# One small GpSimd addition for every second gather instead of every gather

## The chip, the cores and the metric

The kernel runs on one NeuronCore of a Trainium2 chip. The metric is the device time of one execution in microseconds (us); lower is better. The engines are named as the profile names them: PE (TensorE matmuls) and PEld (its weight loads), DVE (VectorE), ACT (ScalarE), POOL (GpSimd) and SP (SyncE, which only issues DMAs here).

## What is computed

Four images of 128 channels and 64 x 64 pixels go through two layers. The first is attention with four heads over all 4096 pixels. The second upsamples nothing here (the features already have the size), computes an offset field with two convolutions, and samples a feature map at the offset positions (a deformable 3 x 3 convolution with 8 groups, so 72 sample positions for each pixel). Cut to what matters:

```python
qkv = einsum('bchw,oc->bohw', group_norm(x), qkv_w) + qkv_b
o = softmax(q @ k.T * scale) @ v                      # 4 heads, 4096 x 4096 scores each
x = einsum('bchw,oc->bohw', o, proj_w) + proj_b + x   # layer 0

om = conv2d(conv2d(concat([x, 2 * feat_s]), W_off), W_om, pad=1) + b_om
offset, mask = om[:, :144], sigmoid(om[:, 144:])      # 8 groups x 9 taps
val = bilinear_gather(feat_s, position + offset) * mask   # four neighbours of each position
out = relu(einsum('bgckhw,ogck->bohw', val, W_dcn) + b_dcn) + x
```

## The kernel before

The 4 x 4096 pixels are worked on in 32 steps of 512 pixels, eight for each image. A step has four tiles of 128 pixels. Each engine has its own program, written out by hand, and the engines meet at semaphores. The order on PE in one step is:

- `queries` (L443), then `scores_for_max` (L454): 64 pairs of matmuls into a ring of two PSUM slots, each pair reduced to row maxima by DVE (L628).
- For each of 32 blocks of keys, `scores` (L479 and L480, eight matmuls) and `weigh` (L491 and L494, sixteen matmuls). Between them ACT takes the exponential of two ring slots (L364). ACT waits for PE's `ring_full` and `p_used`; PE waits for ACT's `ring_free`.
- `project` and `offset_conv` (L502 to L515), from which DVE computes the sample positions of the tiles (`points`, L696 to L712). The last of these writes the indices (L710).
- In between, at four places of the step, `sample_tile` of an earlier tile: DVE weights the gathered patches (L726) and sums them (L729), PE transposes the sums (L526), ACT copies them out of PSUM (L376), PE multiplies with the weights (L531), ACT applies the relu (L381), DVE adds it to the features (L736).

POOL does nothing but the gathers. For each tile it waits until the indices are there (`idx_ready`) and until the tile two before has been summed (`val_ready`, so that one of the two halves of `g` is free). Then comes one addition on one column (L271), which carries the waits, and then 72 indirect DMAs (L297), each of which fetches 128 rows of 256 bytes from the table of patches. Ahead of each of them stands one addition of a 128 x 1 column to itself (L294). It writes its own column of `carrier`, and nobody reads the result; the last one of a tile raises `rested`, which POOL itself waits for before it writes the same columns again. `RUN` and `RESTS` set how many: `RESTS` additions ahead of every `RUN`-th gather.

The gathers of a step run one step and more behind its attention, so after the last attention (step 31) there are still eight tiles to gather and to sample. Before that, each tile's gathers lie beside the attention of a later step.

The names that the steps of the prediction need: L297 the gather, L294 the addition ahead of it, L271 the addition at a tile's start, L364 the exponentials, L454 and L628 the maxima, L531 and L381 the last two steps of a sampled tile.

Of the kernel before, what the change touches and what calls it, by code (L numbers as in the profile page):

```python
# [40 lines left out]
PART_ROWS = ((0, 1, 0, 1), (2, 0))  # L41
QPART_ROWS = ((0, 0, 1, 1), (0, 2))
USES_OM = SUB // 2
RUN, RESTS = 1, 1
STEP_COLS = SUB + 1
assert USES_KV % 2 == 0 and USES_ATT % 2 == 0 and USES_OM % 2 == 0

# [797 lines left out]
```

How the kernel before makes its waits and increments, by code:

```python
        def wait_slot_free(eng, before, k):  # L177
            if positive(before):
                eng.wait_ge(ring_free[k % 2], before)
# [1 line left out]
        def wait_slot_read(eng, before, k):  # L182
            eng.wait_ge(ring_free[k % 2], before + 1)
# [1 line left out]
        def wait_slot_full(eng, before, k):  # L186
            eng.wait_ge(ring_full, before * 2 + (k % 2 + 1))
# [6 lines left out]
            def __call__(self, instruction):  # L195
                instruction.then_inc(self.sem, 1)
                self.n += 1
                self.eng.wait_ge(self.sem, self.first + self.n)
# [22 lines left out]
        @block.sync  # L221
# [4 lines left out]
            def prepare(b):  # L226
                if positive(b):
                    sp.wait_ge(p_used, b * (STEPS_B * KT))
                sp.dma_start(xb.rearrange("p (s n) -> p s n", s=STEPS_B),
                             x[bass.ds(b * STEPS_B, STEPS_B), :, :].rearrange("s c n -> c s n")).then_inc(x_loaded, 16)
                for c in range(USE_K):
                    u, n = USE_GN + c, slice(c * 1024, (c + 1) * 1024)
                    wait_slot_read(sp, before_kv(b, u), u)
                    sp.dma_start(k_parts[:, :, n].rearrange("a c n -> c a n"), k_made).then_inc(k_spilled, 16)
                    sp.wait_ge(k_spilled, b * (16 * USE_K) + 16 * (c + 1))
                    for dst, parts in zip((k1, k2), PART_ROWS):
                        for r, part in enumerate(parts):
                            sp.dma_start(dst[r * HD:(r + 1) * HD, :, n],
# [20 lines left out]
            walk(sp, prepare, step)
            sp.wait_ge(out_stored, 16 * STEPS)
```

## Time and profile before

| | us |
|---|---|
| Time, median of three runs | 19576.68 |
| Lowest and highest run | 19573.92 and 19612.91 |
| The profiled execution, its own time | 19599.16 |
| Its span, first to last instruction | 19597.3 |
| PE busy (matmuls) | 8776.6 |
| POOL busy | 10803.6 |
| DVE busy | 5251.0 |
| ACT busy | 2416.0 |

The profiled execution lies 22.5 us over the median. No engine is busy for more than 55% of the span. A share of busy time is a mean over stretches that are unlike each other, so the rows below are taken from stretches: with gathers, without gathers, and after the last attention. "Idle before" in a row is the time for which the engine had nothing running just ahead of the instruction, with what released it; "issue" means that the profile shows no releaser, and "remote" that it was an update whose instruction the profile doesn't tie to it.

### The profile page before, as it was taken

The page shows a single profiled execution, that of the slowest core. Times are in us where ns is not written, and L with a number is a line of the kernel's source. Part 1 is how long each engine was busy: PE and PEld are TensorE (multiplying, and loading weights), DVE is VectorE, ACT ScalarE, POOL GpSimd, SP SyncE. Part 2 cuts the span into 40 slices and gives each one's busy share as a digit, 9 for nine tenths or more (in the row PEclk, how much of TensorE's full clock was granted, in tenths as well). Part 3 has the DMA queues.
Part 4 walks back from the last instruction along what each step waited for, and adds up shares of the span by engine and source line. Part 5 has one row for each costly group of instructions (what it writes and reads, how often), then busy time and mean ns, then how long its engine had stood idle before and what let it go on. Part 6 is the DMA issues. An engine that isn't in the chain of part 4 may idle for free. (4 is left out here: it accounts for less than half of the span.)

```text
span 19597.3 us, 112464 instructions
## 1 busy us (share of the span) xinstructions
PE 8776.6 (45%) x34962; PEld 2826.8 (14%) x35536; DVE 5251.0 (27%) x5460; ACT 2416.0 (12%) x2844; POOL 10803.6 (55%) x18565
## 2 busy tenths in 40 slices
PE   5444444444344444444444454444444444444420
PEld 1111111111111111111111111111111111111110
DVE  4231222322223212323123231223312233312321
ACT  2111101111011111111111011101111011111000
POOL 0545565555655556554565555565455655555667
PEclk8666666667666666667666666666766666666655
DMA  2211010010100000001000000010100100000101
GB/s 78 57 50 51 16 23 19 19 41 17 22 19 19 18 21 18 20 20 39 21 18 20 20 19 21 16 23 20 41 20 17 22 19 20 18 21 17 22 19 23
DMA packets 474336, 493.92 MB, mean 25 GB/s; under 512 B 165809, under 2 KB 273713, under 8 KB 473649
## 3 DMA queue, kind: packets, MB, share of 16 engines
q0 software_dynamic: 294912, 302.58, 7.5%
q1 hardware_dynamic: 80816, 111.56, 2.1%
q10 hardware_dynamic: 97920, 71.35, 1.2%
q8 instruction: 342, 5.60, 0.1%
q14 instruction: 346, 2.83, 0.0%
HBM read 415.62 MB, written 69.21 MB: 25 GB/s over the span
## 5 line engine op out<-in xcount | busy, mean ns | idle before, releaser
L297 POOL DMA_INDIRECT g<-patches,idx x9216 | 8879.0, 963 | 1837.5 <-issue 1778.1
L271 POOL TENSOR_TENSOR carrier<-carrier 128x1 f32<-128x1 f32 x128 | 25.2, 197 | 6666.2 <-DVE val L729 5986.6
L479 PE MATMUL ring<-q,k 128*128 128x512 bf16 x3618 | 1661.7, 459 | 4345.9 <-ACT p L364 2297.5
L364 ACT ACTIVATE p<-ring 128x1024 f32<-128x1024 f32 x2048 | 2025.0, 1022 | 9248.5 <-remote 6858.9
L628 DVE TENSOR_REDUCE mx<-ring 128x1 f32<-128x1024 f32 x2048 | 2412.4, 1219 | 1553.4 <-PE ring L454 934.9
L454 PE MATMUL ring<-k,q 128*128 128x512 bf16 x4000 | 1809.0, 548 | 2196.2 <-DVE mx L628 1020.8
L480 PE MATMUL ring<-q,k 67*128 67x512 bf16 x4096 | 1883.2, 460 | 951.8 <-ACT p L364 474.1
L494 PE MATMUL ps_l<-p,ones_s 128*32 128x512 f32 x8192 | 1956.7, 656 | 622.9 <-issue 604.3
L294 POOL TENSOR_TENSOR carrier<-carrier 128x1 f32<-128x1 f32 x9216 | 1905.6, 207 | 265.0 <-issue 85.0
L736 DVE TENSOR_TENSOR feat_old<-feat_old,rl 128x128 f32<-128x128 f32 x128 | 36.6, 286 | 5821.8 <-ACT rl L381 5664.7
L650 DVE RECIPROCAL shared<-ps_l 128x512 f32<-128x512 f32 x32 | 107.4, 3357 | 5023.8 <-PE ps_l L494 5023.8
L479 PEld LDWEIGHTS ring<-q,k 128*128 128x128 bf16 x4096 | 442.2, 108 | 6883.4 <-issue 3287.4
L491 PE MATMUL ps_o<-p,v 128*32 128x512 f32 x8192 | 1334.4, 730 | 8.2 <-ACT p L364 8.2
L526 PE MATMUL ps_x<-ident_s,val 128*128 128x128 f32 x1152 | 247.6, 367 | 2011.9 <-DVE val L729 1827.1
L729 DVE TENSOR_REDUCE val<-g 128x1152 f32<-128x4608 f32 x128 | 1009.7, 7888 | 4.4
L376 ACT COPY vt<-ps_x 128x512 f32<-128x512 f32 (+1 forms) x384 | 167.7, 481 | 5891.6 <-PE ps_x L526 5440.4
L454 PEld LDWEIGHTS ring<-k,q 128*128 128x128 bf16 x4096 | 262.5, 106 | 3764.0 <-DVE mx L628 2200.9
L726 DVE TENSOR_TENSOR g<-g,ps_x 128x4608 f32<-128x4608 f32 x128 | 634.0, 4953 | 387.6 <-DMA g<-patches,idx 378.0
L494 PEld LDWEIGHTS ps_l<-p,ones_s 128*32 128x32 f32 x8192 | 423.5, 119 | 2050.7 <-issue 2046.7
L515 PE MATMUL ring<-wom_s,win 128*128 128x216 f32 x2304 | 479.7, 369 | 94.1 <-DVE win L678 48.0
L480 PEld LDWEIGHTS ring<-q,k 67*128 67x128 bf16 x4096 | 452.0, 110 | 437.0 <-issue 209.0
L526 PEld LDWEIGHTS ps_x<-ident_s,val 128*128 128x128 f32 x1152 | 181.1, 184 | 2126.5 <-issue 1369.8
(94 smaller groups left out, 3331.2 us busy)
## 6 DMA issues: line engine op xcount, KB each, us to landing
g<-patches,idx POOLq DMA_INDIRECT x9216
patch_in<-in_fpad ACTq DMA_DIRECT2D x544, 64.0 KB
patches<-patch_out ACTq DMA_DIRECT2D x136, 256.0 KB
k<-k_parts SPq DMA_DIRECT2D x96, 256.0 KB
q<-q_parts SPq DMA_DIRECT2D x192, 128.0 KB
k_parts<-v SPq DMA_DIRECT2D x16, 768.0 KB
q_parts<-p SPq DMA_DIRECT2D x32, 384.0 KB
p<-in_x SPq DMA_DIRECT2D x4, 2048.0 KB, 8.4
```

The costliest lines, as they stand in the source:

```text
L294: last = nc.gpsimd.tensor_tensor(carrier[:, col:col + 1], carrier[:, 0:1], carrier[:, 0:1], ALU.add)
L297: nc.gpsimd.indirect_dma_start(out=g[:, t % 2, j, :], out_offset=None, in_=patches[b], in_offset=bass.IndirectOffsetOnAxis(ap=idx[:, t, j: ...
L364: nc.scalar.activation(p[:, n % 4, :, :], ring[u % 2][:, :, :], ACT.Exp, scale=SCALE)\
L454: last = mm(ring[u % 2][:, i, :], q1[:, h, sub * 128:(sub + 1) * 128], k1[:, h, lo:lo + 512], start=True, stop=True)
L479: mm(ring[u % 2][:, i, :], k1[:, h, n], q1[:, h, :], start=True, stop=False)
L480: last = mm(ring[u % 2][:, i, :], k2[0:67, h, n], q2[:, h, :], start=False, stop=True)
L491: mm(ps_o[h * HD:(h + 1) * HD, :], v[:, kt, h * HD:(h + 1) * HD], p[:, (2 * kt + h // 2) % 4, h % 2, :], start=kt == 0, stop=kt == KT - 1)
L494: last = mm(ps_l[h * HD:(h + 1) * HD, :], ones_s[:, :], p[:, (2 * kt + h // 2) % 4, h % 2, :], start=kt == 0, stop=kt == KT - 1)
L515: last = mm(ring[k % 2][:, i, 0:OMC], lhs, wom_s[:, tap, :], start=tap == 0, stop=tap == TAPS - 1)
L628: V.tensor_reduce(mx[:, n, c:c + 1], ring[u % 2][:, :, :], AX.XY, ALU.max).then_inc(ring_free[u % 2], 1)
L726: then(V.tensor_tensor(patch, patch, w4.unsqueeze(2).to_broadcast([128, SAMPLES * 4, GC]), ALU.mult))
L729: V.tensor_reduce(val[:, :].rearrange("p (j c) -> p j c", c=GC), g[:, t % 2, :, :].rearrange("p j (k c) -> p j c k", c=GC), AX.X, ALU.add)\
```

## The change

One constant: `RUN` goes from 1 to 2.

```diff
-RUN, RESTS = 1, 1
+RUN, RESTS = 2, 1
```

In the loop over the 72 gathers of a tile, `if j % RUN == 0` is then true for every second one, so L294 runs 36 times a tile instead of 72 times (4608 times in all instead of 9216). `carrier` shrinks from 74 columns to 38. `rested` is raised by the addition ahead of gather 70 instead of that ahead of gather 71, and the waits stay what they were. Nothing else is changed on any engine; the gathers and their order are the same.

## Rows read from the trace of the kernel before

**Rows 1.** The page: span, and busy time of each engine.

```profile
span 19597.3 us, 112464 instructions
PE 8776.6 (45%) x34962; PEld 2826.8 (14%) x35536; DVE 5251.0 (27%) x5460; ACT 2416.0 (12%) x2844; POOL 10803.6 (55%) x18565
```

**Rows 2.** Waits over the whole span: who waited for whom, us, times, longest.

```profile
POOL carrier L271 <- DVE val L729: 5986.6, 90, 129.3
...
DVE g L726 <- DMA g<-patches,idx: 378.0, 7, 66.2
```

**Rows 3.** Line L650, once a step: count, duration, first and last start.

```profile
L650 DVE RECIPROCAL shared<-ps_l x32: 3356/3358/3358, 352.8 to 18709.9; 128x512 f32<-128x512 f32 x32
```

**Rows 4.** Stretches: us, busy (x count) of PE, PEld, DVE, ACT, POOL, clock, DMA, GB/s.

```profile
9960.00:10020.00 60.00, 19.58 (x43) 3.58 (x44) 0.00 (x0) 3.07 (x3) 49.55 (x86) 0.59 0.12 24
10020.00:10080.00 60.00, 19.40 (x44) 3.76 (x46) 0.00 (x0) 4.10 (x4) 49.10 (x85) 0.53 0.11 23
...
10260.00:10320.00 60.00, 50.84 (x291) 19.17 (x295) 5.37 (x6) 23.44 (x27) 0.00 (x0) 0.89 0.00 1
```

**Rows 5.** ACT in order of time while POOL gathers: start, us, instruction, idle before.

```profile
10068.07 1.02 ACT L364 ACTIVATE p<-ring 128x1024 f32<-128x1024 f32 x1 [29.42 <-remote]
10073.65 1.02 ACT L364 ACTIVATE p<-ring 128x1024 f32<-128x1024 f32 x1 [4.56 <-remote]
10099.90 1.02 ACT L364 ACTIVATE p<-ring 128x1024 f32<-128x1024 f32 x1 [25.22 <-remote]
```

**Rows 6.** The same line on ACT while POOL does nothing.

```profile
10270.01 1.94 ACT L364 ACTIVATE p<-ring 128x1024 f32<-128x1024 f32 x2 [1.81 <-PE ring L480]
10273.72 1.94 ACT L364 ACTIVATE p<-ring 128x1024 f32<-128x1024 f32 x2 [1.77 <-PE ring L480]
```

**Rows 7.** Stretches for L628 alone: us, DVE busy (x count), clock, DMA, GB/s.

```profile
10392.00:10457.00 65.00, 23.27 (x19) 0.52 0.11 23
10460.00:10501.00 41.00, 40.86 (x35) 0.62 0.00 1
```

**Rows 8.** The page's groups: busy us, mean ns, idle before and its releaser.

```profile
L297 POOL DMA_INDIRECT g<-patches,idx x9216 | 8879.0, 963 | 1837.5 <-issue 1778.1
...
L294 POOL TENSOR_TENSOR carrier<-carrier 128x1 f32<-128x1 f32 x9216 | 1905.6, 207 | 265.0 <-issue 85.0
```

**Rows 9.** POOL in order of time, across the border of two tiles.

```profile
10012.61 0.96 POOL L297 DMA_INDIRECT g<-patches,idx  x1 [0.15 <-issue]
10013.59 0.20 POOL L294 TENSOR_TENSOR carrier<-carrier 128x1 f32<-128x1 f32 x1
10013.95 0.96 POOL L297 DMA_INDIRECT g<-patches,idx  x1 [0.15 <-issue]
10014.91 0.21 POOL L271 TENSOR_TENSOR carrier<-carrier 128x1 f32<-128x1 f32 x1
10015.06 0.20 POOL L294 TENSOR_TENSOR carrier<-carrier 128x1 f32<-128x1 f32 x1
10015.42 0.96 POOL L297 DMA_INDIRECT g<-patches,idx  x1 [0.15 <-issue]
```

**Rows 10.** PE after the last attention: the matmuls of two sampled tiles.

```profile
18877.78 4.21 PE L531 MATMUL ps_x<-vt,wdcn_s 128*128 128x128 f32 x18 [0.54 <-issue]
...
19096.25 4.21 PE L531 MATMUL ps_x<-vt,wdcn_s 128*128 128x128 f32 x18 [0.54 <-issue]
```

**Rows 11.** ACT there: the relu of the same two tiles, which waits for them.

```profile
18906.14 0.37 ACT L381 ACTIVATE rl<-ps_x,cols_s 128x128 f32<-128x128 f32 x1 [28.41 <-remote]
...
19123.06 0.37 ACT L381 ACTIVATE rl<-ps_x,cols_s 128x128 f32<-128x128 f32 x1 [26.86 <-remote]
```

**Rows 12.** Stretches between these, for L297: us, POOL busy (x count), clock, DMA, GB/s.

```profile
18881.60:18906.20 24.60, 15.34 (x16) 0.50 0.11 22
19100.00:19123.00 23.00, 16.62 (x18) 0.50 0.13 24
```

**Rows 13.** Stretches after the last attention, columns as in rows 4.

```profile
19200.00:19300.00 100.00, 6.48 (x27) 5.66 (x27) 14.33 (x6) 1.71 (x4) 83.92 (x146) 0.52 0.12 26
19300.00:19400.00 100.00, 6.00 (x27) 5.29 (x27) 13.47 (x4) 1.71 (x4) 82.11 (x142) 0.52 0.11 23
```

## Prediction

> **What bounds the kernel now.** I read the page's busy times first: no engine passes 55% of the span, so no engine is the bound as a whole [rows 1]. Then the waits: POOL spends 5986.6 us waiting for DVE to sum an older tile, in 90 waits, while DVE waits for gathers seven times and for 378 us in all [rows 2]. So the gathers are early, and by this view alone a faster POOL would only wait longer. The third view turns this over. A step lasts (18709.9 - 352.8) / 31 = 592 us [rows 3]. Within it I put stretches of 60 us with and without gathers side by side. With them (86 POOL instructions, so 43 gathers) PE starts 43 or 44 matmuls. Without them it starts 291 in the same loop [rows 4]. PE therefore runs at 44/291 = 0.15 of its pace while POOL gathers, and the granted clock is 0.53 to 0.59 instead of 0.89, which is too little for a factor of six. ACT shows how it looks from the other side: 31.8 us from one block of keys to the next, with a wait of over 25 us that the profile can't tie to an instruction, against 3.7 us without gathers [rows 5, 6]. The stage of the maxima suffers less: 19 reductions in 65 us against 35 in 41 us, a pace of 0.292 / 0.854 = 0.34 [rows 7].
>
> So a step is a chain of two kinds of time: while POOL gathers, the attention creeps; when POOL is done and waits, the attention runs. The wait of POOL ends when the attention has come to the next sampled tile. What shortens a gather stretch therefore shortens the step, although nobody seems to wait for a gather.
>
> **What the change removes on POOL.** Per tile 36 of 72 additions of L294 go; gathers, waits and DMAs stay. What is one addition worth? A gather takes 0.963 us and an addition 0.207 us [rows 8]; the undisturbed pitch from gather to gather is 13.95 - 12.61 = 1.34 us. The addition starts 0.02 us after the gather ends, and 0.15 us lie between its end and the next gather [rows 9]. The trace of before has no gather right behind a gather, so the saving is bounded from both sides. Upper end: the next gather follows as the addition does now, with hardly a gap, and 1.34 - 0.96 = 0.37 us are saved. Lower end: where two additions stand together, the second one starts 0.15 us after the first [rows 9], so one more costs 0.15 us. Still lower, nothing: if a gather needs 0.37 us from the end of the last one anyway and the addition lies under that. I see no way in which leaving it out lengthens the gather itself, but the trace doesn't exclude it. I take the row nearest to the case, a gather behind any finished POOL instruction: it starts 0.15 us after it. Then the pitch without an addition is 0.96 + 0.15 = 1.11 us, and 0.22 us are saved each time (in between the ends). For a tile that is 36 x 0.22 = 7.9 us of about 96.
>
> **What of it reaches the end.** In a stretch with gathers, 1 us less also takes away the progress that PE made in that us, if PE keeps its pace per us. Four tiles a step: three lie beside the exponentials (loss 0.15, gain 0.85 of each us) and one beside the maxima (gain 0.66): 3 x 0.85 + 0.66 = 3.21. A step gains 7.9 x 3.21 = 25.4 us. The sum runs over the tiles of 30 steps, 762 us. After the last attention come eight tiles in which POOL is busy for 82 to 84% of the time and works through about 72 gathers in 100 us, with PE starting 27 matmuls [rows 13]; there the gathers are the chain, and 8 x 7.9 = 63 us are saved in full. The cover there: the sampling of a tile lies beside the next tile's gathers; its slowest part, the 23 to 24 us ahead of the relu (below), stays hidden with tiles of 88 us. Together 825 us: 19599 - 825 = 18774 for the profiled execution; the median of the runs lies 22.5 us under it, so **18750**.
>
> No wait is added. `rested` comes one gather earlier in a tile and its only waiter is POOL itself at the next tile's start. When tiles are gathered sooner, what is late next is the attention itself, which DVE and then POOL wait for; DMA engines are 0.12 busy in these stretches [rows 4], so gathers that are 9% denser don't fill them.
>
> **Does PE keep its pace?** This is the choice on which the sign hangs, because POOL's addition may be what lets PE through. After the last attention PE has little to do, and the delay shows by itself. The 18 matmuls of L531 end 4.21 us after their start, and the relu that waits for them starts at 18906.14 and 19123.06: 24.2 and 22.6 us later [rows 10, 11]. In the first case 16 gathers started in that time, in the second 18 [rows 12]; POOL paused longer in the first, and the release came no earlier. If release went by POOL's instructions (one addition and one gather each), 18 gathers at the first case's pitch would have taken 27 us. So I take a pace by time, not by gathers or additions. Two cases are thin evidence, and the density of gathers in them differs by a fifth, where the change makes them about 9% denser than now.
>
> The Trainium skill has a rule that speaks against all this: SBUF — State Buffer, section Who interferes with whom, says that PE shares its ports with nobody and that a DMA never contends with a compute engine. Rows 4 disagree as far as PE's pace goes, whatever the path is.
>
> **The rivals.**
> 1. *PE gets its turns per POOL instruction.* For it: in rows 4 PE starts one matmul and one weight load per gather and addition. Then a pair of gathers with three instructions instead of four brings 3/4 of the progress per gather. The progress in the gather stretches of a step is about 3 x 80 x 0.15 + 65 x 0.34 = 58 us (80 us: a tile of 96 us less its first 16, in which PE isn't slow yet; an estimate), of which 53 are in the shortened stretches at an equal pace. At 0.75 / 0.917 = 0.82 of the pace 9.6 us a step are lost: 25.4 - 9.6 = 15.8, times 30 plus 63 is 537 us, so 19040.
> 2. *Only the addition lets PE through.* Half of the additions, half of the progress: 26.5 us a step lost against 25.4, minus 33 us over the steps and plus 63 at the end: 19550, no change that can be told.
> 3. *The denser gathers shut PE out: slower.* The place is the same, PE's releases to ACT and DVE. If the additions keep a path just below full, 9% more gathers in a time can stop PE nearly altogether. It decides from about half of the 53 us on. At three quarters lost a step is 39.8 - 25.4 = 14.4 us longer: 432 - 63 = 369 us, 19945; with all lost 20340. For it: in rows 4 and 7 PE is already at 0.15 and 0.34. Against it: the two relus of rows 11.
> 4. *The addition is free.* A gather starts no sooner without it. Then nothing changes: 19577. Against it: the second addition in rows 9 lengthens the pitch, so POOL's instructions are not hidden behind a floor of 1.34 us.
> 5. *PE's slowness is not the gathers' doing* but lies in what those stretches happen to contain. Then only the last eight tiles gain: 19577 - 63 = 19514. Rows 4 to 6 are the same lines in the same loop, which leaves little for it. The skill's rule on ports, named above, would lead here.
>
> **How the numbers follow.** Forecast (pace by time, 18750): 0.45; its own range goes with the saving, from 0.15 us (a tile 5.4 us: 17.3 x 30 + 43 = 563, so 19014) to 0.37 us (13.3: 42.7 x 30 + 106 = 1388, so 18190). Rival 1 (19040): 0.15. Rival 5 (19514): 0.02. Rivals 2 and 4 (19550 to 19577): 0.10. Rival 3 (19700 to 20340): 0.28, more than the two relus alone would leave it, because so little fixes the pace under denser gathers. A measurement of this kernel can tell about 0.2% from no change. Faster by more: 0.45 + 0.15 + 0.02 = 0.62; within: 0.10; slower: 0.28. The range takes the forecast's from 18300 (the upper end of the saving is the less likely one), and reaches over the rivals up to three quarters of the progress lost, 19950.
>
> **What the profile after would show.** The saving: a pitch of about 1.11 us between a gather and a gather right behind it; 0.96 would be the upper end, 1.34 rival 4. The pace: matmuls in 60 us within a gather stretch, still about 44 (forecast), about 36 (rival 1), about 22 (rival 2), or fewer than 15 (rival 3), and ACT's distance between blocks of keys, now near 32 us, longer in the same measure. The end: eight tiles after the last attention at 93 us each instead of 100. I am wrong if a gather behind a gather takes longer than 0.963 us, or if PE's count per us falls by more than half.

## The result, and the profile after

The changed kernel takes **20141.51 us** (median; 20105.77 to 20174.76) against 19577.27 us for the kernel before in the same session: a ratio of **1.0285**, 95% interval 1.0274 to 1.0297. It is slower by 564 us, where 827 us less was forecast. The profiled execution took 20143.1 us, its span is 20141.3 us, 544.0 us over that of before [rows 1].

The page of after, span and busy time of each engine:

```profile
span 20141.3 us, 107856 instructions
PE 8645.7 (43%) x34962; PEld 2783.5 (14%) x35536; DVE 5229.7 (26%) x5460; ACT 2404.2 (12%) x2844; POOL 9748.6 (48%) x13957
```

POOL has 4608 instructions and 1055 us of work less than in [rows 1], as meant. The waits of after (engine, line, releaser: us, times, longest):

```profile
ACT p L364 <- remote: 7324.4, 423, 52.3
POOL carrier L271 <- DVE val L729: 6707.4, 90, 135.8
...
DVE g L726 <- DMA g<-patches,idx: 296.2, 6, 71.7
```

POOL waits 6707.4 us for DVE instead of 5986.6 [rows 2]. The exponentials' wait that the profile ties to no instruction is now up to 52.3 us long in one piece, where the longest of before was 39.1 us. Line L650 of after, once a step:

```profile
L650 DVE RECIPROCAL shared<-ps_l x32: 3356/3358/3359, 351.4 to 19257.3; 128x512 f32<-128x512 f32 x32
```

A step takes (19257.3 - 351.4) / 31 = 609.9 us, 17.7 more than in [rows 3]; from the last L650 to the end of the span it is 884.0 us, against 887.4 before. So the whole loss lies in the steps, and the end hardly gained.

The page's groups on POOL of after (busy us, mean ns, idle before and its releaser):

```profile
L297 POOL DMA_INDIRECT g<-patches,idx x9216 | 8782.3, 953 | 2740.3 <-issue 2719.8
L271 POOL TENSOR_TENSOR carrier<-carrier 128x1 f32<-128x1 f32 x128 | 24.9, 194 | 7436.3 <-DVE val L729 6707.4
...
L294 POOL TENSOR_TENSOR carrier<-carrier 128x1 f32<-128x1 f32 x4608 | 947.3, 206 | 191.1 <-issue 111.7
```

Gathers and additions with the idle time before them took 8879.0 + 1837.5 + 1905.6 + 265.0 = 12887.1 us before [rows 8] and 8782.3 + 2740.3 + 947.3 + 191.1 = 12661.0 us now. The change saved **226.1 us** of them, where the prediction took 128 x 7.9 = 1011. The additions' groups shrank by 1032.2 us, but the idle time before the gathers grew by 902.8. The span still grew by 544.0, so 226.1 + 544.0 = 770.1 us were added to POOL's time at the start of a tile, 6707.4 - 5986.6 = 720.8 of them waiting for DVE. Where the saving went is seen in POOL's instructions in order of time (start, us, instruction, idle before):

```profile
10238.18 0.20 POOL L294 TENSOR_TENSOR carrier<-carrier 128x1 f32<-128x1 f32 x1
10238.53 0.96 POOL L297 DMA_INDIRECT g<-patches,idx  x1 [0.15 <-issue]
10239.80 0.95 POOL L297 DMA_INDIRECT g<-patches,idx  x1 [0.30 <-issue]
10240.76 0.20 POOL L294 TENSOR_TENSOR carrier<-carrier 128x1 f32<-128x1 f32 x1
10241.12 0.96 POOL L297 DMA_INDIRECT g<-patches,idx  x1 [0.15 <-issue]
```

A gather right behind a gather comes 39.80 - 38.53 = 1.27 us after it, behind 0.30 us in which POOL starts nothing, twice the gap behind an addition. Two gathers take 41.12 - 38.53 = 2.59 us, so the mean pitch is 1.29 us, against 1.34 before [rows 9] and 1.22 in the prediction.

Stretches of after (us, then busy time and count of PE, PEld, DVE, ACT, POOL, granted clock, DMA share, GB/s): 180 us of two tiles' gathers beside the loop of keys, and 30 us of that loop without gathers.

```profile
10198.00:10378.00 180.00, 50.50 (x114) 9.20 (x117) 10.41 (x5) 9.32 (x10) 135.29 (x195) 0.54 0.12 25
10540.00:10570.00 30.00, 29.83 (x192) 9.18 (x195) 0.00 (x0) 15.57 (x17) 0.00 (x0) 1.00 0.00 1
```

The kernel before, the same 180 us of its step:

```profile
9934.00:10114.00 180.00, 61.43 (x180) 12.65 (x182) 7.91 (x4) 13.31 (x13) 149.11 (x257) 0.59 0.12 25
```

PE started 180 matmuls in 180 us before and 114 now. Without gathers it does 192 in 30 us. This count, matmuls in 180 us of gathers beside the loop of keys, is the measure used below. It is rough, for it changes from step to step. The next step of each kernel, before first:

```profile
10535.00:10715.00 180.00, 59.87 (x162) 12.10 (x164) 6.45 (x4) 12.29 (x12) 149.84 (x259) 0.59 0.12 25
10816.00:10996.00 180.00, 49.18 (x114) 9.17 (x116) 10.43 (x5) 10.23 (x10) 135.69 (x195) 0.54 0.12 25
```

Last the end of the program, where only sampling is left: PE's matmuls of one tile, and the relu on ACT that waits for them.

```profile
19334.16 3.80 PE L531 MATMUL ps_x<-vt,wdcn_s 128*128 128x128 f32 x18 [0.54 <-issue]
```

```profile
19378.08 0.37 ACT L381 ACTIVATE rl<-ps_x,cols_s 128x128 f32<-128x128 f32 x1 [43.98 <-remote]
```

The relu starts 40.1 us after the last matmul's recorded end; it was 24.2 and 22.6 us in [rows 10, 11]. These are single tiles. After the last L650 eight relus wait like this in each kernel. ACT's whole idle time before them (us, times, longest; the matmuls' own 4 us are in it), before first:

```profile
ACT rl L381 <- remote: 210.6, 8, 34.7
ACT rl L381 <- remote: 267.9, 8, 44.9
```

So the mean wait grew from 26.3 to 33.5 us, and the tile shown is one of the longest. From the matmuls' recorded end the eight delays were 14.3 to 30.4 us before and are 4.0 to 40.7 us now.

### The profile page after: what moved, and what is told of

It reads as the page before. It is cut to its first block, busy times and chain, and to the rows that moved or that the text cites. A ratio compares the mean times of both kernels' runs of the same rounds, so it can differ in the third digit from the quotient of the medians.

```text
span 20141.3 us, 107856 instructions
## 1 busy us (share of the span) xinstructions
PE 8645.7 (43%) x34962; PEld 2783.5 (14%) x35536; DVE 5229.7 (26%) x5460; ACT 2404.2 (12%) x2844; POOL 9748.6 (48%) x13957
## 3 DMA queue, kind: packets, MB, share of 16 engines
q0 software_dynamic: 294912, 302.58, 7.3%
## 4 chain that ended last, share of the span: by engine, by line
another core or an unknown queue 41%; PE 23%; issue 15%; DVE 12%; POOL 3%; ACT 2%; ACTq 1%; DMA 1%; SPq 0%; DVEq 0%; POOLq 0%
DVE mx L628 6%; PE ring L480 4%; PE ps_l L494 4%; PE ps_o L491 4%; PE ring L479 3%; PE ring L454 3%; POOL g L297 3%; PE ring L515 2%; ACT p L364 1%; DVE g L726 1%; PE ps_x L531 1%; DVE val L729 1%; ACTq L332 1%; DVE shared L650 1%
## 5 line engine op out<-in xcount | busy, mean ns | idle before, releaser
L297 POOL DMA_INDIRECT g<-patches,idx x9216 | 8782.3, 953 | 2740.3 <-issue 2719.8
L271 POOL TENSOR_TENSOR carrier<-carrier 128x1 f32<-128x1 f32 x128 | 24.9, 194 | 7436.3 <-DVE val L729 6707.4
L479 PE MATMUL ring<-q,k 128*128 128x512 bf16 x3618 | 1616.6, 447 | 3936.0 <-issue 2353.7
L628 DVE TENSOR_REDUCE mx<-ring 128x1 f32<-128x1024 f32 x2048 | 2399.2, 1218 | 1834.1 <-remote 1173.0
L454 PE MATMUL ring<-k,q 128*128 128x512 bf16 x4000 | 1763.8, 536 | 2509.6 <-issue 1229.1
L494 PE MATMUL ps_l<-p,ones_s 128*32 128x512 f32 x8192 | 2018.2, 660 | 1195.3 <-issue 1189.7
L480 PE MATMUL ring<-q,k 67*128 67x512 bf16 x4096 | 1826.8, 446 | 1232.7 <-issue 828.9
L650 DVE RECIPROCAL shared<-ps_l 128x512 f32<-128x512 f32 x32 | 107.4, 3357 | 5076.0 <-PE ps_l L494 5076.0
L491 PE MATMUL ps_o<-p,v 128*32 128x512 f32 x8192 | 1290.8, 707 | 6.2 <-ACT p L364 6.2
L294 POOL TENSOR_TENSOR carrier<-carrier 128x1 f32<-128x1 f32 x4608 | 947.3, 206 | 191.1 <-issue 111.7
L515 PEld LDWEIGHTS ring<-wom_s,win 128*128 128x128 f32 x2304 | 452.4, 204 | 170.8 <-issue 158.5
```

Of the source, the lines that this page charges most:

```text
L294: last = nc.gpsimd.tensor_tensor(carrier[:, col:col + 1], carrier[:, 0:1], carrier[:, 0:1], ALU.add)
L297: nc.gpsimd.indirect_dma_start(out=g[:, t % 2, j, :], out_offset=None, in_=patches[b], in_offset=bass.IndirectOffsetOnAxis(ap=idx[:, t, j: ...
L454: last = mm(ring[u % 2][:, i, :], q1[:, h, sub * 128:(sub + 1) * 128], k1[:, h, lo:lo + 512], start=True, stop=True)
L479: mm(ring[u % 2][:, i, :], k1[:, h, n], q1[:, h, :], start=True, stop=False)
L480: last = mm(ring[u % 2][:, i, :], k2[0:67, h, n], q2[:, h, :], start=False, stop=True)
L491: mm(ps_o[h * HD:(h + 1) * HD, :], v[:, kt, h * HD:(h + 1) * HD], p[:, (2 * kt + h // 2) % 4, h % 2, :], start=kt == 0, stop=kt == KT - 1)
```

## The experiments

Three theories were tried first. T1: PE gets its turns with POOL's additions, so their number matters. T2: the density of gathers in time matters, however it is made. T3: one addition behind each gather matters, and a second one is only time. All runs edit the kernel before; its own median in these sessions was 19520 to 19558 us.

**Two additions ahead of each gather.**

```
-RUN, RESTS = 1, 1
+RUN, RESTS = 1, 2
```

> Two additions ahead of every gather (RUN 1, RESTS 2). Theory T1, PE gets its turns with POOL's additions: from the relu's delay after the last attention (18 gathers and 18 additions before, 31 and 15.5 with every second addition) a gather is worth 0.3 turns and an addition 1.7. Two additions then bring 3.7 turns a gather instead of 2, the delay falls from 23 us to about 15 us (10 gathers of 1.48 us), and a step of 592 us to about 573: 18950 us. Theory T2, PE's pace hangs on how dense the gathers stand in time, whatever stands between them: pitch 1.48 instead of 1.33 us, also faster, 18700 to 19200. Theory T3, one addition behind each gather is what matters and a second is only time: 42 us more POOL time a step, 85% of it on the path beside the exponentials: about 20600 us.

Measured: **14347.02 us**, ratio 0.7343 (0.7331 to 0.7356). Every theory missed this size; T3 had the sign wrong as well. POOL in order of time, and a stretch of the loop of keys (columns as above):

```profile
8411.21 0.34 POOL L294 TENSOR_TENSOR carrier<-carrier 128x1 f32<-128x1 f32 x2
8411.70 0.96 POOL L297 DMA_INDIRECT g<-patches,idx  x1 [0.15 <-issue]
8412.69 0.34 POOL L294 TENSOR_TENSOR carrier<-carrier 128x1 f32<-128x1 f32 x2
8413.18 0.96 POOL L297 DMA_INDIRECT g<-patches,idx  x1 [0.15 <-issue]
```

```profile
8411.00:8441.00 30.00, 27.50 (x174) 8.12 (x179) 0.00 (x0) 13.79 (x14) 26.62 (x63) 0.99 0.11 23
```

The pitch is 1.48 us, only 0.14 more than before, and beside these gathers PE starts 174 matmuls in 30 us at a granted clock of 0.99, nearly the 192 without any gather. Creeping is gone. What bounds the kernel now is seen in the waits and in POOL's groups:

```profile
DVE g L726 <- DMA g<-patches,idx: 4930.2, 68, 85.8
```

```profile
L297 POOL DMA_INDIRECT g<-patches,idx x9216 | 8882.3, 964 | 1394.9 <-issue 1246.2
...
L271 POOL TENSOR_TENSOR carrier<-carrier 128x1 f32<-128x1 f32 x128 | 26.8, 209 | 666.1 <-DVE idx L710 663.8
```

DVE waits 4930.2 us for gathers instead of 378.0 [rows 2], and POOL, after 663.8 us until its first indices, waits for nobody. The kernel is now 9216 gathers one after the other.

**Four additions ahead of each gather.** `RUN, RESTS = 1, 4`.

> Four additions ahead of every gather (RUN 1, RESTS 4). T1: 7 turns a gather, the relu's delay about 9 us (5 gathers of 1.77 us); POOL's gathers of a step take 510 us, still under the step; about 555 us a step, 18400 us. T2: pitch 1.77 us, so at least as fast as with two additions. T3: about 23000 us, each addition past the first is time alone. A theory by which POOL becomes the bound: 288 x 1.77 = 510 us a step leave 16300 us, so POOL should not be the bound yet.

Measured: 16911.70 us, ratio 0.8657 (0.8641 to 0.8672). All three theories missed, T1 and T2 since they reckoned with a kernel that still creeps, T3 with 23000 us. Nearest was the sum that the expectation itself set aside, 16300 us with POOL as the bound. POOL is the bound, and each further addition is only time:

```profile
DVE g L726 <- DMA g<-patches,idx: 8071.6, 125, 105.8
```

**One addition for a whole tile.** `RUN, RESTS = 72, 1`.

> One addition a tile, 72 gathers in a row (RUN 72). T1: only the gathers' 0.3 turns are left; PE nearly stands in the gather stretches, and the relu's delay reaches the end of the tile's gathers, 60 to 90 us; pitch 1.26 us; about 613 us a step, 20250 us or more. T2: a gather pitch of 1.26 instead of 1.29 us, a little worse than with every second addition, about 20400 us. A theory by which the additions are dead time and the change lost by something else (the place of the addition, the pairs): near or under the time before, 19000 to 19600.

Measured: 20489.47 us, ratio 1.0488 (1.0465 to 1.0511): the direction of the change, further on. At the end of the program, PE's matmuls and the relu of one tile:

```profile
19752.83 4.21 PE L531 MATMUL ps_x<-vt,wdcn_s 128*128 128x128 f32 x18 [0.55 <-issue]
```

```profile
19801.84 0.37 ACT L381 ACTIVATE rl<-ps_x,cols_s 128x128 f32<-128x128 f32 x1 [49.06 <-remote]
```

The relu follows 44.8 us after the matmuls, at a pitch of 1.25 us. The times of T1 (20250 us or more) and T2 (about 20400) are met, but T1's delay of 60 to 90 us is not.

**Two additions for every second gather.** `RUN, RESTS = 2, 2`: as many as before, in pairs.

> Two additions ahead of every second gather (RUN 2, RESTS 2): as many additions as before, in pairs; pitch (1.26 + 0.97 + 0.145 + 0.355) / 2 = 1.365 us a gather. T1: turns go by the number of additions, so 2 a gather as before, relu's delay 24 to 25 us, 19550 to 19800 us. T2: gathers stand 2% less dense than before, so as before or a little faster, 19300 to 19600. T3: every second gather has none behind it, so PE is shut out as in the changed kernel, and time is added: 20200 to 20500 us, delay 40 us.

Measured: 19453.72 us, ratio 0.9964 (0.9948 to 0.9979). The mean pitch is (1.26 + 1.45) / 2 = 1.355 us. The time lies in T2's range and 0.5% under T1's; T3 falls, by 750 us. A stretch of it:

```profile
10416.00:10596.00 180.00, 61.77 (x186) 12.93 (x186) 9.20 (x5) 14.33 (x14) 144.49 (x260) 0.61 0.11 25
```

The delay at the end of the program is another matter. T1 named 24 to 25 us and T3 40 us; there is none. The waits of the relus after the last L650, columns as above:

```profile
ACT rl L381 <- PE ps_x L531: 33.7, 8, 4.3
```

No relu waits longer than 4.3 us, which is the time of its matmuls. The mean pitch differs from that of before by only 0.02 us, so it can be the arrangement in pairs that matters here. No run parts the two at this pitch.

In the steps the number of additions and the density in time have gone together so far. The next four part them.

**As many additions, each longer.** 128 columns instead of one. The output goes round eight buffers, and every fourth addition waits for an older one.

```
+wide = sb("wide", [128, SLOTS, 128], bf16)
...
-last = nc.gpsimd.tensor_tensor(carrier[:, col:col + 1], carrier[:, 0:1], carrier[:, 0:1], ALU.add)
+if i % (SLOTS // 2) == 0 and positive(before):
+    pool.wait_ge(rested, before)
+nc.gpsimd.tensor_tensor(wide[:, i % SLOTS, :], ident_s[:, :], ident_s[:, :], ALU.add).then_inc(rested, 1)
```

> One addition ahead of each gather as before, but each 128 columns wide instead of one (its output goes round eight buffers, so that every fourth addition also waits for one four gathers older). The pitch from gather to gather should rise from 1.33 us to 1.42-1.55 us. Theory T1 (PE gets its turns by the number of POOL's additions): as many additions as before, so the attention creeps as before or a little less: 19300 to 19900 us. Theory T2 (the pitch in time decides): at a pitch of 1.47 us as with two additions the creeping goes and POOL is the bound: 662 + 9216 x (pitch + 0.013), 14350 us at 1.472, 13900 at 1.42, 15050 at 1.55.

Measured: 15041.36 us, ratio 0.7712 (0.7689 to 0.7735). POOL in order of time:

```profile
8292.49 0.41 POOL L296 TENSOR_TENSOR wide<-ident_s 128x128 bf16<-128x128 f32 x1
8293.05 0.96 POOL L298 DMA_INDIRECT g<-patches,idx  x1 [0.16 <-issue]
8294.03 0.41 POOL L296 TENSOR_TENSOR wide<-ident_s 128x128 bf16<-128x128 f32 x1
8294.60 0.96 POOL L298 DMA_INDIRECT g<-patches,idx  x1 [0.16 <-issue]
```

The pitch is 1.55 us, and T2's sum for that pitch, 15050, is met. T1, with 19300 or more for an unchanged number of additions, falls.

**The changed kernel with its addition made longer.** The same edit, with `RUN = 2` and four buffers.

> The change (an addition for every second gather only) with that addition 128 columns wide: half as many additions as before, and a mean pitch of (1.26 + 1.42 to 1.55) / 2 = 1.34 to 1.41 us, which is that of before or over it. T1 (number of additions): 20000 to 20300 us, as the changed kernel. T2 (mean pitch): 19520 us or less, by the pitch down to about 14000 us. A third theory, T3, that a gather right behind a gather is what shuts PE out: over 19450 us, like two additions for every second gather.

Measured: 18470.97 us, ratio 0.9467 (0.9438 to 0.9496). This is the changed kernel's number and order of instructions, yet 1670 us faster than it. Two gathers and an addition:

```profile
8289.81 0.96 POOL L298 DMA_INDIRECT g<-patches,idx  x1 [0.16 <-issue]
8291.08 0.94 POOL L298 DMA_INDIRECT g<-patches,idx  x1 [0.30 <-issue]
8292.03 0.42 POOL L296 TENSOR_TENSOR wide<-ident_s 128x128 bf16<-128x128 f32 x1
8292.60 0.96 POOL L298 DMA_INDIRECT g<-patches,idx  x1 [0.16 <-issue]
```

```profile
8224.00:8404.00 180.00, 70.82 (x224) 16.32 (x224) 5.93 (x4) 16.37 (x16) 149.09 (x195) 0.62 0.12 25
```

The pair takes 92.60 - 89.81 = 2.79 us, a mean pitch of 1.395; 224 matmuls in 180 us instead of 114. T1 (20000 to 20300 us) and T3 (over 19450) fall.

**One and a half additions for each gather.** `RUN, RESTS = 1, 2`, and `for _ in range(j % 2, RESTS)`.

> Two additions ahead of every even gather, one ahead of every odd one: 1.5 for a gather, mean pitch about (1.333 + 1.472) / 2 = 1.40 us. If the creeping stays away as with two additions, POOL is the bound: 662 + 9216 x 1.415 = 13700 us, under the 14347 us of two additions. T1, in proportion to the number of additions: midway between 19520 and 14347, 16900 us. A threshold between 1.40 and 1.47 us of pitch: 19000 us or more.

Measured: 18357.80 us, ratio 0.9409 (0.9380 to 0.9438). None of the three figures was near. What counts is its neighbour: at the same mean pitch of 1.40 us it has three times as many additions as the run above and is within 0.6% of it, with 216 matmuls where that had 224. At the end of the program the two differ: with long additions behind every second gather no relu waits longer than 4.3 us, with one and a half additions five of them wait for 106.6 us in all, up to 25.9 us each. So an equal mean pitch gives nearly an equal time, but not an equal delay at the end.

```profile
8134.00:8314.00 180.00, 63.01 (x216) 15.24 (x220) 4.02 (x4) 17.13 (x19) 157.52 (x320) 0.64 0.12 25
```

**Four additions for every second gather.** `RUN, RESTS = 2, 4`.

> Four additions ahead of every second gather: as many as with two ahead of each, but every second gather stands right behind another. Mean pitch (1.26 + 1.77) / 2 = 1.51 us. T1 (number) and T2 (mean pitch) both: the creeping goes, POOL is the bound, 662 + 9216 x 1.52 = 14700 us. T3 (a gather right behind a gather shuts PE out): the creeping stays, 18000 to 19500 us.

Measured: 14630.04 us, ratio 0.7500 (0.7478 to 0.7523). Every second gather stands right behind another, as in the changed kernel, and PE isn't held up. T3 falls again; in the steps it is the mean pitch, 1.50 us here, that counts.

Next, where the creeping ends, and what of a gather causes it.

**Two additions for three gathers in four**, `RUN, RESTS = 1, 2` and `range(int(j % 4 == 0), RESTS)`, **and for seven in eight**, with `j % 8`.

> Two additions ahead of three gathers in four and one ahead of the fourth: mean pitch 1.333 + 0.75 x 0.139 = 1.437 us, between 1.40 (18358 us, creeping) and 1.472 (14347 us, none). If PE's matmuls per us in a gather stretch go on rising as they did from pitch 1.25 to 1.40 (one per 2.1, 1.8, 1.4, 1.2, 0.8 us), they reach PE's full pace near 1.44 to 1.45 us, and POOL is just the bound: 662 + 9216 x 1.45 = 14025 us, with some creeping left up to 16000. If the creeping goes in a jump nearer to 1.472: over 17500 us.

> Two additions ahead of seven gathers in eight and one ahead of the eighth: mean pitch 1.333 + 0.875 x 0.139 = 1.455 us, between 1.431 (16214 us, some creeping) and 1.472 (14347 us, none). If the creeping ends where PE's matmuls per us reach full pace on the line through pitches 1.25 to 1.43, it is all but gone, and POOL is the bound: 662 + 9216 x 1.465 = 14165 us, to 14600 with a rest of it. If it ends only just below 1.472: 15000 to 15600 us.

Measured: 16214.11 us, ratio 0.8296 (0.8282 to 0.8310), at a pitch of 1.437 us by the expectation's sum, and 14911.33 us, ratio 0.7615 (0.7582 to 0.7648), at 1.455. Both lie between the cases that their expectations named: there is no jump, and what is left of the creeping dies out only towards 1.48 us. A stretch of each:

```profile
8194.00:8374.00 180.00, 109.09 (x466) 30.25 (x475) 16.91 (x8) 38.34 (x40) 159.00 (x345) 0.73 0.12 24
```

```profile
8388.00:8568.00 180.00, 115.48 (x575) 37.65 (x582) 17.85 (x8) 45.66 (x51) 158.84 (x356) 0.78 0.11 25
```

**Half the bytes.** Each row of a gather is 32 values long instead of 64, from another place of the table (`g` is set to zero once at the start, here and in the next run).

```
-out=g[:, t % 2, j, :], out_offset=None, in_=patches[b],
+out=g[:, t % 2, j, 0:PATCH // 2], out_offset=None, in_=patches[b].rearrange("r (h d) -> (r h) d", h=2),
```

> As before (one addition for each gather), but each of the 128 rows of a gather is half as long (32 values instead of 64; they come from another place of the table, so the samples are wrong ones). Theory B, the bytes that the gathers move delay PE: the creeping goes or falls much, under 18000 us. Theory P, it is the gather as an instruction with its 128 rows, whatever their length: pitch 1.333 us as before and 19350 to 19700 us.

Measured: 19520.58 us, ratio 0.9991 (0.9979 to 1.0004). The gathers' DMA queue (packets, MB, share of 16 engines' span) moved 151.58 MB, half of the 302.58 of before, for nothing:

```profile
q0 software_dynamic: 294912, 151.58, 5.2%
```

A stretch of it. The count, 145, is a little under the 180 and 162 of before at the same pitch:

```profile
9844.00:10024.00 180.00, 54.41 (x145) 11.32 (x144) 6.60 (x4) 10.23 (x10) 148.73 (x258) 0.61 0.08 13
```

**Half the rows.** `out=g[0:64, ...]` with `idx[0:64, ...]`.

> As before, but a gather fetches 64 rows instead of 128 (the lower half of the partitions only; the others stay zero). POOL's gather should get shorter than 0.96 us, by up to one half, and the pitch fall to 0.85 to 1.33 us. Theory P1, each gather costs something hidden of about 1.45 us, whatever its rows: a shorter pitch makes the creeping as bad as with no additions (one matmul per 2 us) while stretches get shorter: 17500 to 20500 us. Theory P2, it goes by rows: about 0.72 us a gather, less than the pitch, so the creeping is gone and POOL has room: under 14347 us, by the length of a step without creeping, 10500 to 14000 us.

Measured: 19932.09 us, ratio 1.0195 (1.0178 to 1.0212), slower than before although half the rows of the gathers are left out. POOL in order of time, a stretch, and the gathers' queue:

```profile
9990.91 0.91 POOL L298 DMA_INDIRECT g<-patches,idx  x1 [0.15 <-issue]
9991.84 0.20 POOL L295 TENSOR_TENSOR carrier<-carrier 128x1 f32<-128x1 f32 x1
9992.19 0.90 POOL L298 DMA_INDIRECT g<-patches,idx  x1 [0.15 <-issue]
```

```profile
10094.00:10274.00 180.00, 54.23 (x150) 11.29 (x149) 12.06 (x5) 13.31 (x13) 141.04 (x256) 0.59 0.07 13
```

```profile
q0 software_dynamic: 294912, 151.58, 4.6%
```

A gather of half the rows takes 0.90 us instead of 0.96, the pitch falls to 1.28 us, and the kernel slows, as theory P1 allowed; P2, by rows, falls. Bytes don't matter. Rows matter little: at nearly the changed kernel's pitch of 1.29 us PE starts 150 matmuls instead of 114, and the time is 1% less; the creeping doesn't end. What counts most is the number of gathers in a time. Whether it is the instruction or its packets is open, for each gather is 294912 / 9216 = 32 packets in both runs, as in all the others.

**The matmuls ahead of the relu done twice.** This doubles the sampled sum and is meant for the end of the program, where the relu's wait shows alone.

```
-for tap in range(TAPS):
-    last = mm(ps_x[1][:, 0:128], wdcn_s[:, tap, :], vt[:, tap, :], start=tap == 0, stop=tap == TAPS - 1)
+for k in range(2 * TAPS):
+    tap = k % TAPS
+    last = mm(ps_x[1][:, 0:128], wdcn_s[:, tap, :], vt[:, tap, :], start=k == 0, stop=k == 2 * TAPS - 1)
```

> The kernel before, with the nine matmuls ahead of each relu done twice (18 records become 36; the sum and with it the output are doubled there). At the program's end, where only a sampled tile is left beside the gathers, the relu started 22.6 and 24.2 us after the last of its matmuls had begun, 16 and 18 gathers later. Theory N (each instruction of PE waits for turns between gathers, and the recorded starts hide it): the delay goes by the number of PE's instructions and becomes 40 us or more. Theory W (what waits is PE's signal of completion, once for a hand-over): 20 to 28 us as before, and 19500 to 19800 us in all.

Measured: 19894.48 us, ratio 1.0178 (1.0147 to 1.0209). PE's matmuls of a tile, the relu, and the stretch between them for the gathers alone (us, busy and count of POOL, clock, DMA share, GB/s):

```profile
19165.56 6.77 PE L532 MATMUL ps_x<-vt,wdcn_s 128*128 128x128 f32 x36 [0.54 <-issue]
```

```profile
19225.33 0.37 ACT L381 ACTIVATE rl<-ps_x,cols_s 128x128 f32<-128x128 f32 x1 [59.82 <-remote]
```

```profile
19172.00:19225.00 53.00, 35.97 (x38) 0.55 0.11 24
```

The relu comes 53.0 us after the matmuls' recorded end instead of 23 to 24, with 38 gathers in between for 36 matmuls; before, it was 16 and 18 gathers for 18 [rows 12]. Over the eight relus of the end the waits are 406.8 us instead of 210.6. So the delay goes with what PE has to do ahead of the relu (theory N), about one gather for each matmul at this pitch, and the signal alone (theory W) falls. Doubling the matmuls doubles their columns too, so instructions and work aren't parted here. The records show the matmuls as started within 6.77 us all the same.

Put in order of the mean pitch (where nothing delays POOL), the runs give one curve of the time, with half the rows a little beside it. Each count is of one stretch.

| mean pitch, us | kernel | matmuls in 180 us | time, us |
|---|---|---|---|
| 1.25 | one addition a tile | 78 in 158 us | 20489 |
| 1.28 | half the rows | 150 | 19932 |
| 1.29 | **the change** | 114, 114 | 20142 |
| 1.33 | before; half the bytes | 180, 162; 145 | 19577; 19521 |
| 1.355 | pairs of additions | 186 | 19454 |
| 1.395 | long additions, every second gather | 224 | 18471 |
| 1.40 | one and a half | 216 | 18358 |
| 1.437 | two for three in four | 466 | 16214 |
| 1.455 | two for seven in eight | 575 | 14911 |
| 1.48 | two | POOL is the bound | 14347 |
| 1.50 | four for every second | POOL is the bound | 14630 |
| 1.55 | one long | POOL is the bound | 15041 |
| 1.75 | four | POOL is the bound | 16912 |

The half rows stand off it, by 1% in time. The delays at the end of the program don't follow it: none at 1.355 and 1.395 us, where every second gather stands right behind another, and up to 25.9 us at 1.40. Of these kernels the one with two additions is the best: 0.7343 of before and 14347 / 20142 = 0.71 of the changed kernel, with one constant changed.

## Why the prediction was wrong

Two steps failed, the size of the saving and PE's constant pace; the second one turned the sign.

**The bound and the chain: right.** PE creeps while POOL gathers, and the step is made of creeping and running. The two additions show that the gathers do it: the same loop beside gathers went from 44 matmuls in 60 us [rows 4] to 174 in 30. Rival 5 falls by this, and where the Trainium skill (SBUF — State Buffer, section Who interferes with whom) says that PE shares its ports with nobody and that a DMA never contends with a compute engine, the measurement decides as far as PE's pace goes; half the bytes changing nothing agrees that the gathers' traffic isn't what holds PE up.

**The saving of an addition: wrong in size, by a factor of 4.5.** Forecast were 0.22 us each; undisturbed it is 2 x 1.34 - 2.59 = 0.09 us, and over the whole span 226.1 / 4608 = 0.049 us. The step that failed is the choice of the nearest row, "a gather behind any finished POOL instruction": behind a gather the gap is 0.30 us, not 0.15. That explains 0.09. What goes from there to 0.049 is that POOL is held up too while PE creeps. By the idle time ahead of the gathers, less 0.15 us behind an addition and 0.30 behind a gather, POOL lost some 1837.5 - 9216 x 0.15 = 455 us before and 2740.3 - 4608 x 0.45 = 667 us after; with two additions, where nothing creeps, it is 1394.9 - 9216 x 0.15 = 13 us, within the rounding of the gaps. The lower end, nothing, with its reason that a gather may need a time of its own behind a gather, was nearly the truth, and it belonged into the forecast's own range, which began at 0.15 us. Rival 4 had this mechanism, but as a time of no change, without asking what the same few hundredths do to PE.

**PE keeps its pace by time: wrong, and the sign hung on it.** In 180 us PE starts 114 matmuls instead of 180. What a step lost can be reckoned: 226.1 / 32 = 7.1 us of gather time saved, times 3.21 / 4 by the prediction's own weights is 5.7 us; yet the step grew by 17.7, so 23.4 us of progress went, some 0.44 of the 53 us that stood at stake. The prediction read the constant pace out of two relus with 24.2 and 22.6 us. These were two of eight whose delays go from 14.3 to 30.4 us, so their nearness was chance. They differed in density over their own wait but not in the pitch set by POOL's program, and at the new pitch the mean wait of the eight is 33.5 us instead of 26.3.

**Rival 3 has the place, the sign and the lever, but not the size of either side.** "A path just below full" is how the curve looks: a steep fall of pace with a few hundredths of pitch. It put the turn of the sign at half of the progress lost, since it set a saving of 25.4 us a step against it. With 5.7 us saved the loss of 0.44 decides already. It also expected 9% denser gathers; 4% did it.

**Rivals 1 and 2, turns by POOL's instructions or additions: wrong.** Three times as many additions at an equal pitch give an equal time (though not an equal delay at the end), and an equal number at another pitch 0.77 of the time. The trace of after alone could not have told this: 114 / 180 = 0.63 of the pace lies between rival 1's 0.82 and rival 2's half, and 114 / 3 = 38 matmuls in 60 us is next to the 36 that the prediction named for rival 1. The mark named for being wrong, a count that falls by more than half, was too far off as well, since it rested on the larger saving; the other mark, a gather that takes longer than 0.963 us, did not come up either (0.95).

**The end: wrong in size, its mechanism not shown.** It took 884.0 us instead of 887.4; 63 us were forecast. With 0.049 us an addition the same sum is 8 x 36 x 0.049 = 14, still four times the 3.4 measured. In pairs, with gathers no denser than before, the end takes 866.8 us, and there no relu waits. So at the end the holding-up of PE and POOL seems to count for more than the additions.

What stays open is the path. The profile calls PE's delay "remote" or "issue", its records show the matmuls as started, and no run shows what of a PE instruction waits. That PE goes on in the share of time that the gathers leave, whatever they move, fits the steps of all these runs; the delays at the end, which pairs of additions take away, it doesn't explain. Two paths look free in the packet records of the traces. With 32 packets to a gather, counted off in order, the last one ends 2.10 us (median) after the gather's start in the kernel before, 2.09 in the changed one and 2.05 with two additions, so the gathers' transfers don't pile up. The larger of the two instruction queues, q8, has 342 packets in each of the three, which take 1.05, 1.00 and 1.02 us (median).

## What to carry to other kernels

Before making a stream of indirect gathers denser, look at the other engines' count of instructions in a stretch with gathers and in one without; where one creeps, the spacing of the gathers is a lever of its own, and it can be worth more to make them sparser than denser. Sweep that spacing in small steps from both sides until the creeping is gone and POOL has become the bound; here the best time stood just there. Try the arrangement as well as the mean: at the end of this program pairs of additions took a delay away that single ones left. A pause that looks like overhead on an idle engine may be what keeps a busy one going; a saving on it is worth nothing until the pace of its neighbours is known at the new density.

## What the runs showed of the hardware that was not expected

- A gather right behind a gather starts 0.30 us after its end, behind an addition 0.15 us; leaving out an addition of 0.20 us saved 0.049 us on average.
- PE's pace beside gathers goes from 114 matmuls in 180 us at a mean pitch of 1.29 us to 575 at 1.455, with the same engine, loop and data; the granted clock goes with it, 0.54 to 0.78, and is 0.99 in the 30 us shown at 1.48 us.
- POOL is held up with PE: gaps ahead of the gathers that are longer than 0.15 and 0.30 us make up some 455 us before, 667 after and 13 with two additions.
- At the end of the program pairs of additions (mean pitch 1.355 us) leave no relu waiting longer than 4.3 us, single ones (1.33 us) up to 34.7.
- The hold-up goes by the number of gathers (32 packets each) and by PE's matmuls: half the bytes gave a ratio of 0.9991, half the rows made a gather only 0.06 us shorter and the kernel slower, and twice the matmuls made the waits of the last eight relus 406.8 us instead of 210.6.
